# Expert slots worked out for groups of four and two blocks, and three of eight chunks of the last sum moved to ScalarE and GpSimd

## The chip, the cores and the metric

The kernel runs on one core of a Trainium2 chip. The metric is the device time of one execution in microseconds. A core has TensorE (matrix products, called PE in the rows, its weight loads PEld), VectorE (DVE), ScalarE (ACT), GpSimd (POOL) and SyncE (SP, which here only issues DMAs).

## The reference

One layer of a gated transformer on x of 16 blocks by 128 tokens by 128 features: an attention whose raw scores are smoothed by a 3x3 kernel made from a context, and then a mixture of 32 experts, of which each token takes two. The change touches the routing and the last sum of the second part:

```python
logits = xt @ gate_w + gate_b
probs = jax.nn.softmax(logits, axis=-1)
top_w, top_i = jax.lax.top_k(probs, K)                  # K = 2
w = top_w / jnp.sum(top_w, axis=-1, keepdims=True)
flat_e = top_i.reshape(-1)
oh = jax.nn.one_hot(flat_e, E, dtype=jnp.int32)         # E = 32
pos_all = jnp.cumsum(oh, axis=0) - 1
pos = jnp.take_along_axis(pos_all, flat_e[:, None], axis=1)[:, 0]
valid = pos < C
...
y_flat = ye[flat_e, jnp.minimum(pos, C - 1)] * valid[:, None].astype(x.dtype)
y = (y_flat.reshape(T, K, D) * w[..., None]).sum(axis=1)
...
x = x + jnp.tanh(g_ffn[0]) * ffn(_layernorm(x))
```

A token's slot at its expert is the number of earlier choices of the same expert, so the slots of one block of 128 tokens need the counts of all blocks ahead of it.

## The kernel before

**Stages.** A context stage (to about 70 us in the profiled execution), sixteen attention blocks, the routing, 32 experts in four turns of eight, and the last sum. Rows of tokens go to the experts through a buffer in HBM: GpSimd's indirect DMAs (`scatter_rows`, L470) write each block's normalised rows, once per choice, to the slot held in `qi`, and SyncE loads them back tile by tile once all are written. The experts' results go to `ys_d` by indirect DMAs of the same kind and come back as `yg`.

**Attention steps.** `run_causal` (L294) gives every engine the same walk over c = 0 to 91; b = c // 4 is the step, hg = c % 4 the group of heads in it. Steps 0 to 15 hold a block's attention, and the later steps of the walk finish what lags behind: block n gets its residual sum x1 in step n + 3 (L922 on VectorE, then statistics, the deviation on GpSimd in `deviation`, and `normalise`), its transposed rows in step n + 4 and its 32 gate scores in step n + 5 (`logits`). From step 16 on there is no attention left, only this lag. Each engine executes its own list strictly in order, and waits on semaphores at the places written in it.

**Routing, by pairs of blocks.** For two blocks n and n + 1 (n even), three pieces follow:
- `choose` (L505), in two halves: the first finds the best expert of each token (step n + 6, hg 1), the second masks it and finds the second best (step n + 7, hg 1), then adds both to the counts `cnt`. Every operation in it waits for the one before (`link`).
- `add_counts` (L477) on GpSimd at the head of step n + 8: two additions to the running sum `csum`.
- `places` on TensorE (L555; step n + 8, hg 1): the counts ahead of each token by two products, and `place` on VectorE (L535; step n + 8, hg 2): six small operations that end with `qi` (L552).

Then `scatter_rows` on GpSimd, four indirect DMAs (two blocks, two choices), at the end of step n + 9, and for the last pair after the walk. The order on GpSimd within a step is: running sums, products for the next block (`products`, needed by TensorE in the same step), the band's values, `deviation` of b - 3, the copy of the rows of b - 4 (`keep_rows`), the bias (`add_projb`), scatters.

**The last sum.** The output's 16 blocks are eight chunks of two. SyncE issues eight loads of `yg`, in order. VectorE waits for each chunk and runs four scalar_tensor_tensor operations (L1145 twice, L1149 twice: x1 + first expert's row times its weight, then plus the second's). Stores of even chunks are issued by SyncE, of odd chunks by ScalarE (`store`, L289).

Of the kernel before, what the change touches and what calls it, by code (L numbers as in the profile page):

```python
# [10 lines left out]
ALU = mybir.AluOpType  # L11
# [39 lines left out]
ROOM = 9000  # L51
EPS = 1e-5
# [28 lines left out]
def program(nc, a, out, xs_d, ys_d, kern_d, kd, qd):  # L81
    ctx = ExitStack()
    with ctx:
# [69 lines left out]
        def in_room(way, shape):  # L153
# [37 lines left out]
               for u in range(2)]  # L191
# [18 lines left out]
        lg, rank = sb("lg", [128, 4, E]), sb("rank", [128, 2, E])  # L210
# [3 lines left out]
        r1 = sb("r1", [128, 2, 2, E])  # L214
# [26 lines left out]
        names = ("st_kd c_pos c_posps c_place st_xs st_bg dest_ready c_o4 c_o4sb ld_first ld_hist ld_const ld_x ld_mask st_kern ld_taps st_zero zeros_ready st_out dve pool_init "  # L241
# [4 lines left out]
                 "xnT_ps xnT_sb qkv_sb s_kept "  # L246
# [139 lines left out]
        def _(sp):  # L386
# [90 lines left out]
        def add_counts(pool, n):  # L477

            pool.wait_ge(s["c_cnt"], n + 1)
# [21 lines left out]
        def logits(dve, n, u):  # L501
            dve.wait_ge(s["c_lg"], n + 1)
            dve.tensor_tensor(lg[:, n % 4 if isinstance(n, int) else u, :], bank[7][:, 2 * D:2 * D + E], gate_b[:], ALU.add).then_inc(s["c_lgsb"], 1)

        def choose(dve, n, k):  # L505

            two = bass.ds(n, 2)
            at = n % 4 if isinstance(n, int) else 0
            lg2 = lg[:, at:at + 2, :]
            links = [n * 4 + 4 * k]  # L510
# [6 lines left out]
            if k:  # L517
                link(dve.scalar_tensor_tensor(lg2, oh[:, 0, two, :], -BIG, lg2, ALU.mult, ALU.add))
            else:
                dve.wait_ge(s["c_lgsb"], n + 2)  # L520
            link(dve.tensor_reduce(top[:, k, two], lg2, AX.X, ALU.max))
            for u in range(2):
                ins = dve.scalar_tensor_tensor(rank[:, u, :], lg[:, at + u, :], top[:, k, bass.ds(n + u, 1)], down[:], ALU.is_ge, ALU.mult)
            link(ins)
            link(dve.tensor_reduce(left[:, k, two], rank[:], AX.X, ALU.max))
            chosen = dve.tensor_tensor(oh[:, k, two, :], down[:].rearrange("p (o e) -> p o e", o=1).broadcast_to([128, 2, E]),
                                       left[:, k, two].rearrange("p (b o) -> p b o", o=1).broadcast_to([128, 2, E]), ALU.is_equal)
            if k == 0:
                link(chosen)
            else:  # L530
                chosen.then_inc(s["c_chosen"], 2)
                dve.wait_ge(s["c_chosen"], n + 2)
                dve.tensor_tensor(cnt[:, two, :], oh[:, 0, two, :], oh[:, 1, two, :], ALU.add).then_inc(s["c_cnt"], 2)

        def place(dve, n):  # L535

            two = slice(n, n + 2)
            links = [n // 2 * 5]
# [6 lines left out]
            dve.wait_ge(s["c_posps"], n // 2 + 1)  # L545
            before_them = bank[0][:, 0:2 * E].rearrange("p (o b e) -> p o b e", o=1, e=E).broadcast_to([128, 2, 2, E])
            link(dve.tensor_tensor(r1[:], oh[:, :, two, :], before_them, ALU.mult))
# [935 lines left out]
```

## Time and profile before

| | us |
|---|---|
| median of three runs | 397.07 (395.23 to 398.08) |
| the profiled execution | 398.23 |
| its span, first to last instruction | 396.0 |
| VectorE busy | 258.6 |
| TensorE busy | 304.7 |
| GpSimd busy | 175.3 |
| ScalarE busy | 213.8 |

The profiled execution is 1.16 us above the median, and 2.2 us of it lie outside its span. Busy shares are means over stages with different limits; a stage is read from its own windows. The granted clock of TensorE is 1.00 at 2.4 GHz and 0.50 at 1.2 GHz, the two levels that it has.

### The profile page before, as it was taken

How to read it: one execution, taken by the hardware profiler on the slowest of the kernel's cores; microseconds unless marked ns; L12 is line 12 of the kernel's file. 1: busy time of each engine (PE TensorE's matmuls, PEld its weight loads, DVE VectorE, ACT ScalarE, POOL GpSimd, SP SyncE). 2: the span in 40 equal slices, each digit the busy share in tenths (PEclk: the TensorE clock that was granted, in tenths of full speed). 3: DMA queues.
4: the chain of work that ended last, by engine and by line, in shares of the span. 5: the costliest groups of instructions: out<-in, count | busy, mean ns of one | idle time of the engine just before them, and what ended most of it. 6: DMA issues, size and time to landing. Idle time of an engine off the chain costs nothing.

```text
span 396.0 us, 7914 instructions
## 1 busy us (share of the span) xinstructions
PE 304.7 (77%) x2173; PEld 223.8 (57%) x2173; DVE 258.6 (65%) x979; ACT 213.8 (54%) x672; POOL 175.3 (44%) x335
## 2 busy tenths in 40 slices
PE   2749799799999987897878979831019999999910
PEld 1528555456556655564555656521009999999900
DVE  0999754777788888998979757764302444444337
ACT  1048555588778877768767568800013455554400
POOL 3025500444344445537386362856530544555420
PEclk9969878999999999999999889975557999999975
DMA  7798854375542211123221120001123989895137
GB/s 213 194 316 253 293 218 118 108 197 164 169 133 81 60 47 45 35 59 88 62 87 31 31 88 2 28 13 34 36 70 99 282 284 299 275 308 164 40 117 221
DMA packets 61542, 53.09 MB, mean 134 GB/s; under 512 B 8159, under 2 KB 50063, under 8 KB 61327
## 3 DMA queue, kind: packets, MB, share of 16 engines
q1 hardware_dynamic: 56814, 46.70, 39.3%
q0 software_dynamic: 2304, 4.74, 3.5%
q10 hardware_dynamic: 2384, 1.18, 1.1%
q8 instruction: 17, 0.28, 0.3%
q14 instruction: 23, 0.19, 0.1%
HBM read 34.63 MB, written 16.81 MB: 130 GB/s over the span
## 4 chain that ended last, share of the span: by engine, by line
PE 44%; DVE 21%; POOL 8%; DMA 8%; ACT 7%; issue 7%; SPq 4%; DVEq 1%; ACTq 0%; POOLq 0%
PE bank L1391 9%; PE bank L1399 9%; PE bank L1213 6%; PE bank L1278 5%; POOL xs_d L474 5%; DVE room L932 4%; ACT p L700 3%; PE bank L1232 2%; DMA kd<-pre 2%; PE bank L1301 2%; DVE pre L898 2%; ACT room L682 2%; PE bank L1212 2%; DVE room L935 2%; DMA histb<-in_histb 2%
## 5 line engine op out<-in xcount | busy, mean ns | idle before, releaser
L700 ACT ACTIVATE p<-bank,room 128x128 f32<-128x128 f32 x256 | 73.3, 371 | 20.6 <-DVE room L935 19.4
L1213 PE MATMUL bank<-eh_all,pre 128*128 128x512 f32 x128 | 66.6, 602 | 0.0
L815 ACT ACTIVATE room<-bank,b 128x154 f32<-128x154 f32 x128 | 39.3, 391 | 44.4 <-PE bank L1391 44.4
L671 POOL DMA_INDIRECT ys_d<-eh_all,dest x40 | 38.4, 960 | 50.2 <-DVE eh_all L1118 49.6
L932 DVE TENSOR_REDUCE room<-bank 128x4 f32<-128x512 f32 x64 | 44.1, 689 | 12.4 <-PE bank L1213 12.1
L694 ACT ACTIVATE pT<-bank 128x512 f32<-128x512 f32 x64 | 38.3, 598 | 24.2 <-PE bank L1219 22.7
L1219 PEld LDWEIGHTS bank<-ident,p 128*128 128x128 f32 x256 | 32.1, 142 | 33.7 <-issue 32.0
L1391 PE MATMUL bank<-room,w1r 128*128 128x154 f32 (+1 forms) x256 | 40.9, 305 | 0.0
L1399 PE MATMUL bank<-room,w2r 128*128 128x154 f32 x256 | 39.2, 296 | 0.0
L1232 PE MATMUL bank<-pT,vflat 128*32 128x128 f32 x512 | 27.3, 285 | 15.5 <-ACT room L719 15.0
L1219 PE MATMUL bank<-ident,p 128*128 128x128 f32 x256 | 38.5, 273 | 0.0
L1391 PEld LDWEIGHTS bank<-room,w1r 128*128 128x128 f32 x256 | 36.7, 199 | 0.0
L592 POOL TENSOR_TENSOR room<-vflat,room 128x128 f32<-128x128 f32 x16 | 6.6, 410 | 65.0 <-ACT room L704 65.0
L1399 PEld LDWEIGHTS bank<-room,w2r 128*128 128x128 f32 x256 | 35.3, 192 | 0.0
L1122 DVE TENSOR_SCALAR eh_all<-bank,b 128x154 f32<-128x154 f32 x32 | 12.1, 378 | 26.5 <-PE bank L1399 26.5
L572 POOL TENSOR_TENSOR pre<-room,pre 128x128 f32<-128x128 f32 (+1 forms) x64 | 26.5, 444 | 0.0
L1213 PEld LDWEIGHTS bank<-eh_all,pre 128*128 128x128 f32 x128 | 25.0, 196 | 2.5 <-issue 0.3
L1212 PE MATMUL bank<-near_b,ident_b 128*128 128x512 bf16 x64 | 24.9, 390 | 1.5 <-ACT p L700 1.1
L1232 PEld LDWEIGHTS bank<-pT,vflat 128*32 128x32 f32 x512 | 10.1, 108 | 27.2 <-ACT room L719 19.0
L568 POOL TENSOR_TENSOR room<-headmask,room 128x320 f32<-128x320 f32 x16 | 12.0, 751 | 22.6 <-DVE room L909 12.1
L630 POOL COPY eh_all<-room 128x256 f32 x16 | 8.8, 580 | 28.6 <-ACT room L741 28.5
L1118 DVE COPY eh_all<-bank 128x128 f32<-128x128 f32 x40 | 11.5, 289 | 14.6 <-PE bank L1278 14.6
(208 smaller groups left out, 631.6 us busy)
## 6 DMA issues: line engine op xcount, KB each, us to landing
w1r<-in_w SPq DMA_DIRECT2D x32, 256.0 KB, 4.5
w2r<-in_w SPq DMA_DIRECT2D x32, 256.0 KB, 4.4
kd<-pre SPq DMA_DIRECT2D x12, 256.0 KB, 3.6
eh_all<-kd SPq DMA_DIRECT2D x64, 48.0 KB
pre<-qd SPq DMA_DIRECT2D x64, 48.0 KB
xs_d<-in_c_bg SPq DMA_DIRECT2D x1, 2580.0 KB, 11.4
x<-xs_d SPq DMA_DIRECT2D x40, 64.5 KB, 3.2
ys_d<-zeros SPq DMA_DIRECT2D x8, 256.0 KB, 3.1
```

The lines of the kernel that those rows point to most:

```text
L572: ins = pool.tensor_tensor(prod[:, lag, 1 + lag:T + 1], qflat[:, b * ROW + 1 + lag:(b + 1) * ROW], kflat[:, b * ROW + 1:(b + 1) * ROW - la ...
L671: pool.indirect_dma_start(ys_d, bass.IndirectOffsetOnAxis(ap=dest[:, g:g + 1], axis=0), yrow[g % RING], None).then_inc(st_ys[g % RING], 16)
L694: act.activation(pT[hg % 2][:].rearrange("p h t -> p (h t)"), bank[4 + hg % 2][:], ACT.Copy).then_inc(s["c_pT"], 1)
L700: ins = act.activation(p[hg % 2][:, hh, :], bank[2 + hg % 2][:, hh * T:(hh + 1) * T], ACT.Exp, bias=nm[u][:, h:h + 1])
L815: ins = act.activation(he[u % 2][:, c, :], bank[2 * (u % 2) + c // 2][:, (c % 2) * CAP:(c % 2 + 1) * CAP], ACT.Gelu, bias=b1[:, e, c:c + 1])
L932: dve.tensor_reduce(nraw[:, hs], bank[2 + hg % 2][:].rearrange("p (h t) -> p h t", h=GHEADS), AX.X, ALU.max, negate=True).then_inc(s["dve_ ...
L1212: pe.matmul(bank[2 + hg % 2][:], ident_b[:], near_b[:].rearrange("p h t -> p (h t)"), start=True, stop=False)
L1213: pe.matmul(bank[2 + hg % 2][:], qs[u][:, hg, :], kbd[u][:, :, hg, :], start=False, stop=True).then_inc(s["c_conv"], 1)
L1219: ins = pe.transpose(bank[4 + hg % 2][:, hh * T:(hh + 1) * T], p[hg % 2][:, hh, :], ident[:])
L1232: ins = pe.matmul(bank[6][32 * hh:32 * hh + 32, g * T:(g + 1) * T], vflat[:, first:first + 32], pT[g % 2][:, hh, :], start=True, stop=True)
L1391: ins = pe.matmul(bank[2 * (u % 2) + c // 2][:, (c % 2) * CAP:(c % 2 + 1) * CAP], w1r[:, u, c * 128:c * 128 + 128], xeT[:, bass.ds(e * STR ...
L1399: ins = pe.matmul(bank[4 + u % 2][:, 0:CAP], w2r[:, u, c, :], he[u % 2][:, c, :], start=c == 0, stop=c == FC - 1)
```

## The change

Three tables (`GROUPS`, `CHOICE`, `PLACE`) replace the rule by pairs. The sixteen blocks form groups of 4, 4, 2, 2, 2 and 2. The two halves of a group's choice stand in the steps of `CHOICE`, its slots in the step and head group of `PLACE` (TensorE's part one head group earlier), and `SCATTER` says which blocks' rows go out at the end of which step. For a group of four the comparison and the ranking, one operation per block before, are two operations over all four blocks. From block 12 on (`LONG`) VectorE makes the running sums itself, right behind the choice. Semaphores that count groups now count one per group; a few of the branch that doesn't run here share other semaphores.

In the last sum, chunks 1, 3 and 5 (`SIDE`) are scaled by their weights in place by ScalarE and added by GpSimd, two additions of 256 elements each; VectorE keeps the other five. ScalarE issues the odd chunks' stores behind all of its scaling.

```diff
+GROUPS = [(0, 4), (4, 4), (8, 2), (10, 2), (12, 2), (14, 2)]
+CHOICE = [(8, 9), (12, 13), (14, 15), (16, 16), (18, 18), (20, 20)]
+PLACE = [(10, 2), (14, 2), (16, 2), (17, 2), (18, 3), (20, 3)]
+SCATTER = {10: (0,), 11: (1,), 12: (2,), 13: (3,), 14: (4, 5), 15: (6, 7), 16: (8, 9), 17: (10, 11), 19: (12, 13), 21: (14, 15)}
+LONG = 12
+SIDE = (1, 3, 5)
...
-        def scatter_rows(pool, n):
-            pool.wait_ge(s["c_place"], n + 2)
-            for m in (n, n + 1):
+        def scatter_rows(pool, ns):
+            pool.wait_ge(s["c_place"], 1 + max(g for g, (n, w) in enumerate(GROUPS) if n in ns or n < ns[0]))
+            pool.wait_ge(s["c_xcopy"], ns[-1] + 1)
+            for m in ns:
...
+            link(dve.tensor_reduce(top[:, k, these], lgs, AX.X, ALU.max))
+            if w == 4:
+                link(dve.tensor_tensor(rank[:], lgs, top[:, k, these].rearrange("p (b o) -> p b o", o=1).broadcast_to(wide), ALU.is_ge))
+                link(dve.tensor_tensor(rank[:], rank[:], levels, ALU.mult))
...
+            dve.tensor_tensor(cnt[:, these, :], oh[:, 0, these, :], oh[:, 1, these, :], ALU.add).then_inc(s["c_cnt"], 1)
+            if n >= LONG:
+                dve.wait_ge(s["c_cnt"], g + 1)
+                for m in range(n, min(n + w, B - 1)):
+                    dve.wait_ge(s["c_csum"], m + 1)
+                    dve.tensor_tensor(csum[:, m + 1, :], csum[:, m, :], cnt[:, m, :], ALU.add).then_inc(s["c_csum"], 1)
...
-                if u == 0 and there(b - 8, B):
-                    for n in (b - 8, b - 7):
-                        add_counts(pool, n)
+                for g, (n, w) in enumerate(GROUPS):
+                    if n < LONG and PLACE[g][0] == b:
+                        for m in range(n, n + w):
+                            add_counts(pool, m)
...
-                if u == 1 and there(b - 9, B):
-                    if b == 9:
+                if b in SCATTER:
+                    if b == min(SCATTER):
                         pool.wait_ge(s["st_bg"], 16)
-                    scatter_rows(pool, b - 9)
+                    scatter_rows(pool, SCATTER[b])
...
-            scatter_rows(pool, B - 2)
...
+            for i, c in enumerate(SIDE):
+                two = slice(c * NY, (c + 1) * NY)
+                pool.wait_ge(s["scaled"], 2 * i + 1)
+                pool.tensor_tensor(x1[:, two, :], x1[:, two, :], yg[:, 0, two, :], ALU.add).then_inc(s["side_x"], 1)
+                pool.wait_ge(s["scaled"], 2 * i + 2)
+                pool.wait_ge(s["side_x"], i + 1)
+                pool.tensor_tensor(xn[:, two, 0:D], x1[:, two, :], yg[:, 1, two, :], ALU.add).then_inc(s["side_y"], 1)
...
+            act.wait_ge(s["wt_ready"], 1)
+            for c in SIDE:
+                act.wait_ge(ld_yg[c], 16)
+                for k in range(2):
+                    for n in range(c * NY, (c + 1) * NY):
+                        ins = act.activation(yg[:, k, n, :], yg[:, k, n, :], ACT.Copy, scale=wt[:, k, n:n + 1])
+                    ins.then_inc(s["scaled"], 1)
...
-                if hg == 1 and u == 0 and there(b - 6, B):
-                    choose(dve, b - 6, 0)
-                if hg == 1 and u == 1 and there(b - 7, B):
-                    choose(dve, b - 7, 1)
-                if hg == 2 and u == 0 and there(b - 8, B):
-                    place(dve, b - 8)
+                for g in range(len(GROUPS)):
+                    for k in range(2):
+                        if hg == 1 and CHOICE[g][k] == b:
+                            choose(dve, g, k)
+                    if PLACE[g] == (b, hg):
+                        place(dve, g)
...
+            for c in range(B // NY):
+                if c in SIDE:
+                    continue
+                dve.wait_ge(ld_yg[c], 16)
```

**VectorE, the first half of a choice.** Before, in step 6 and every second step after it, behind the statistics of the block (`mv`):

```order
L491 BN_AGGR mv<-st 128x2
L521 TENSOR_REDUCE top<-lg 128x2
L523 SCALAR_TENSOR_TENSOR rank<-lg,top,down 128x32 x2
L525 TENSOR_REDUCE left<-rank 128x2
L526 TENSOR_TENSOR oh<-down,left 128x64
L932 TENSOR_REDUCE room<-bank 128x4
```

After, in steps 8 and 12 (the two-block form above stays for the last four groups):

```order
L502 BN_AGGR mv<-st 128x2
L534 TENSOR_REDUCE top<-lg 128x4
L536 TENSOR_TENSOR rank<-lg,top 128x128
L537 TENSOR_TENSOR rank<-rank,down 128x128
L542 TENSOR_REDUCE left<-rank 128x4
L543 TENSOR_TENSOR oh<-down,left 128x128
L975 TENSOR_REDUCE room<-bank 128x4
```

Four blocks now pass in five operations of twice the width, and steps 6, 7 and 11 hold no such rows.

**GpSimd, the lag behind attention.** Before, from the bias of block 15 in step 16 to the second of the remaining sets of scatters (`xs_d`), with the deviations of blocks 14 and 15 (`var`, `rs`) and the running sums (`csum`):

```order
L563 TENSOR_TENSOR x<-x,projb 128x128
L462 TENSOR_TENSOR var<-mv,eps 128x1
L464 TENSOR_TENSOR rs<-var,eps 128x1
L468 COPY xr<-xn 128x128
L474 DMA xs_d<-xn,qi 9216x129
...
L481 TENSOR_TENSOR csum<-csum,cnt 128x32 x2
L462 TENSOR_TENSOR var<-mv,eps 128x1
L464 TENSOR_TENSOR rs<-var,eps 128x1
L468 COPY xr<-xn 128x128 x2
L474 DMA xs_d<-xn,qi 9216x129
```

After, from the same bias:

```order
L587 TENSOR_TENSOR x<-x,projb 128x128
L485 DMA xs_d<-xn,qi 9216x129
...
L492 TENSOR_TENSOR csum<-csum,cnt 128x32 x2
L472 TENSOR_TENSOR var<-mv,eps 128x1
L474 TENSOR_TENSOR rs<-var,eps 128x1
L478 COPY xr<-xn 128x128
L485 DMA xs_d<-xn,qi 9216x129
...
L472 TENSOR_TENSOR var<-mv,eps 128x1
L474 TENSOR_TENSOR rs<-var,eps 128x1
L478 COPY xr<-xn 128x128 x2
L485 DMA xs_d<-xn,qi 9216x129
```

The first set has moved ahead of the deviation of block 14, the second ahead of that of block 15, and no running sum stands behind the second set or later.

## Rows read from the trace of the kernel before

**Rows 1.** The page, chain that ended last, shares of the span by engine

```profile
PE 44%; DVE 21%; POOL 8%; DMA 8%; ACT 7%; issue 7%; SPq 4%; DVEq 1%; ACTq 0%; POOLq 0%
```

**Rows 2.** Windows, steps 5 to 13: length, busy us (instructions), PEclk, DMA share, GB/s

```profile
125.03:135.38 10.35, 10.24 (x82) 6.46 (x81) 9.12 (x31) 8.60 (x29) 5.26 (x13) 1.00 0.22 60
135.38:146.82 11.44, 10.25 (x82) 6.47 (x81) 10.06 (x37) 8.63 (x29) 5.24 (x13) 1.00 0.17 47
146.82:159.07 12.25, 10.25 (x82) 6.47 (x81) 10.66 (x39) 8.59 (x29) 5.70 (x15) 1.00 0.17 51
159.07:170.87 11.80, 10.66 (x85) 6.61 (x84) 10.90 (x42) 8.32 (x27) 5.36 (x13) 1.00 0.20 58
170.87:182.94 12.07, 9.89 (x81) 6.40 (x80) 9.80 (x38) 8.97 (x32) 7.57 (x15) 1.00 0.23 67
182.94:194.99 12.05, 10.82 (x86) 6.76 (x85) 11.43 (x43) 8.41 (x27) 7.50 (x18) 1.00 0.18 52
194.99:206.78 11.79, 9.72 (x80) 6.22 (x79) 9.50 (x39) 8.90 (x32) 7.29 (x14) 1.00 0.26 73
206.78:219.39 12.61, 10.75 (x83) 7.12 (x82) 11.94 (x42) 8.38 (x29) 7.72 (x19) 0.92 0.18 54
219.39:233.56 14.17, 12.15 (x82) 7.79 (x81) 9.70 (x38) 8.83 (x31) 8.15 (x16) 0.86 0.21 66
```

**Rows 3.** Groups by line: line engine op, shapes xcount | busy us, mean ns | idle before

```profile
L568 POOL TENSOR_TENSOR room<-headmask,room 128x320 f32<-128x320 f32 x16 | 12.0, 751 | 22.6 <-DVE room L909 12.1 <-PE bank L1200 10.1
L523 DVE SCALAR_TENSOR_TENSOR rank<-lg,top,down 128x32 f32<-128x32 f32 x32 | 6.8, 252 | 0.6
L741 ACT ACTIVATE room<-pre 128x256 f32 x16 | 5.7, 408 | 1.9 <-DVE pre L1016 1.4
L526 DVE TENSOR_TENSOR oh<-down,left 128x64 bf16<-128x64 f32 x16 | 4.6, 288 | 1.1
L525 DVE TENSOR_REDUCE left<-rank 128x2 f32<-128x64 f32 x16 | 3.5, 220 | 0.5
L548 DVE TENSOR_REDUCE pos<-r 128x4 f32<-128x128 f32 x8 | 2.3, 286 | 0.3
```

**Rows 4.** Timeline, GpSimd and VectorE in steps 9 and 13: start us, us, operation

```profile
174.01 0.41 POOL L592 TENSOR_TENSOR room<-room 128x128 f32<-128x128 f32 x1
...
174.00 1.30 DVE L898 SCALAR_TENSOR_TENSOR room<-room,taps 128x128 f32<-128x128 f32 x3
...
228.10 0.87 DVE L898 SCALAR_TENSOR_TENSOR room<-room,taps 128x128 f32<-128x128 f32 x3
```

**Rows 5.** Timeline of GpSimd, scatters behind attention: first of each set, and the last

```profile
263.98 1.07 POOL L474 DMA_INDIRECT xs_d<-xn,qi  x1 [0.15 <-issue]
...
272.43 1.05 POOL L474 DMA_INDIRECT xs_d<-xn,qi  x1 [1.31 <-DVE qi L552]
...
279.75 0.98 POOL L474 DMA_INDIRECT xs_d<-xn,qi  x1 [1.81 <-DVE qi L552]
...
286.93 0.99 POOL L474 DMA_INDIRECT xs_d<-xn,qi  x1 [1.74 <-DVE qi L552]
...
290.75 0.96 POOL L474 DMA_INDIRECT xs_d<-xr,qi  x1 [0.30 <-issue]
```

**Rows 6.** Timeline of VectorE behind attention: normalising (L495) and the end of slots (L552)

```profile
260.77 0.16 DVE L552 SCALAR_TENSOR_TENSOR qi<-code,q 128x4 int32<-128x4 f32 x1
...
270.41 0.35 DVE L495 TENSOR_SCALAR xn<-x,mv,rs 128x128 f32<-128x128 f32 x1 [3.92 <-POOL rs L464]
...
271.98 0.16 DVE L552 SCALAR_TENSOR_TENSOR qi<-code,q 128x4 int32<-128x4 f32 x1
```

**Rows 7.** Timeline of VectorE, last sum: the two waits for DMA, and the last row

```profile
384.51 0.61 DVE L1145 SCALAR_TENSOR_TENSOR x<-pre,wt,x 128x128 f32<-128x128 f32 x2 [4.83 <-DMA pre<-ys_d]
...
389.46 0.61 DVE L1145 SCALAR_TENSOR_TENSOR x<-pre,wt,x 128x128 f32<-128x128 f32 x2 [0.67 <-DMA pre<-ys_d]
...
393.14 0.60 DVE L1149 SCALAR_TENSOR_TENSOR xn<-pre,wt,x 128x128 f32<-128x128 f32 x2
```

More of the change, by code:

```diff
@@ L502, in logits, with choose @@
             dve.wait_ge(s["c_lg"], n + 1)
[L503 to L510, printed above, removed]
+            dve.tensor_tensor(lg[:, n % 8, :], bank[7][:, 2 * D:2 * D + E], gate_b[:], ALU.add).then_inc(s["c_lgsb"], 1)
+        def choose(dve, g, k):
+            n, w = GROUPS[g]
+            these = slice(n, n + w)
+            lgs = lg[:, n % 8:n % 8 + w, :]
+            wide = [128, w, E]
+            levels = down[:].rearrange("p (o e) -> p o e", o=1).broadcast_to(wide)
+            links = [LINKS[g] + k * (5 if w == 4 else 4)]
             def link(ins):
@@ L517, in choose @@
             if k:
-                link(dve.scalar_tensor_tensor(lg2, oh[:, 0, two, :], -BIG, lg2, ALU.mult, ALU.add))
+                link(dve.scalar_tensor_tensor(lgs, oh[:, 0, these, :], -BIG, lgs, ALU.mult, ALU.add))
             else:
[L520 to L527, printed above, removed]
+                dve.wait_ge(s["c_lgsb"], n + w)
+            link(dve.tensor_reduce(top[:, k, these], lgs, AX.X, ALU.max))
+            if w == 4:
+                link(dve.tensor_tensor(rank[:], lgs, top[:, k, these].rearrange("p (b o) -> p b o", o=1).broadcast_to(wide), ALU.is_ge))
+                link(dve.tensor_tensor(rank[:], rank[:], levels, ALU.mult))
+            else:
+                for u in range(w):
+                    ins = dve.scalar_tensor_tensor(rank[:, u, :], lg[:, n % 8 + u, :], top[:, k, n + u:n + u + 1], down[:], ALU.is_ge, ALU.mult)
+                link(ins)
@@ L528, in choose @@
+            link(dve.tensor_reduce(left[:, k, these], rank[:, 0:w, :], AX.X, ALU.max))
+            chosen = dve.tensor_tensor(oh[:, k, these, :], levels, left[:, k, these].rearrange("p (b o) -> p b o", o=1).broadcast_to(wide),
+                                       ALU.is_equal)
             if k == 0:
                 link(chosen)
[L530 to L533, printed above, removed]
@@ L540, in link, with place @@
+        def place(dve, g):
+            n, w = GROUPS[g]
+            these = slice(n, n + w)
+            links = [g * 5]
             def link(ins):
@@ L551, in place @@
[L551 to L559 removed]
+            dve.wait_ge(s["c_posps"], g + 1)
@@ L1189, in pe_any @@
                     gate(pe, i * 2 + u, u)
-            for n in range(0, B, 2):
-                places(pe, n)
+            for g in range(len(GROUPS)):
+                places(pe, g)
         def pe_causal(pe):
@@ L1249, in step @@
                     transpose_rows(pe, b - 4, u)
-                if hg == 1 and u == 0 and there(b - 8, B):
-                    if there(b - 2, B):
-                        pe.wait_ge(s["c_o"], b - 1)
-                    places(pe, b - 8)
+                for g in range(len(GROUPS)):
+                    if PLACE[g] == (b, hg + 1):
+                        if there(b - 2, B):
+                            pe.wait_ge(s["c_o"], b - 1)
+                        places(pe, g)
                 if hg == 3 and there(b - 1, B):
```

109 lines of the change are left out of this document (59 added, 50 removed).

## The prediction

> **What bounds the kernel now.** I read the chain of work that ended last first [rows 1]: TensorE holds 44% of it, VectorE 21%, GpSimd 8%. No engine bounds the whole span, so I went by stages. The change touches three of them: the sixteen attention steps, the tail of the routing between the last attention step and the first expert, and the last sum.
>
> In the **attention stage** I cut the trace at the starts of VectorE's L922, one per step (its window is called by the step's b) [rows 2]. Step 5 has no choice of experts and no slots, and lasts 10.35 us with TensorE busy 10.24 of it: that is the floor, set by the ring TensorE, VectorE, ScalarE. Each step with routing work lies above it. Step 6 (first half of a choice) is 1.09 longer, step 7 (second half) 1.90, step 8 (first half and slots) 1.45, step 9 1.72, step 10 1.70, step 11 1.44, step 12 2.26, step 13 3.82. The reader is to see that VectorE's work adds to the step nearly one for one: the first half of a choice for two rows is a reduction of 0.22, two comparisons of 0.25, a reduction of 0.22 and one operation of 0.29 [rows 3], 1.23 us, and step 6 grows by 1.09. Slots for two rows cost 0.36 (step 8 less step 6) to 0.61 (step 10 less step 6). Steps 12 and 13 carry something else: their granted clock is 0.92 and 0.86, a stretch at the lower of TensorE's two levels (1.2 GHz instead of 2.4). Against the means of steps 8 and 10 (12, 1.58) and 9 and 11 (13, also 1.58) that costs 0.68 and 2.24.
>
> In the **tail** GpSimd is the path: its indirect DMAs to xs_d go out in sets of four, and after attention four sets remain, starting at 263.98, 272.43, 279.75 and 286.93; the last single one starts at 290.75 [rows 5]. Within a set they follow each other 1.27 us apart (290.75 less 286.93 is three of them), so a set holds the engine 4.8. The other 2.4 to 3.6 us between sets are waits for VectorE's slots (qi, L552). The first experts wait for the last of these writes.
>
> In the **last sum** VectorE takes eight chunks of four operations, 1.05 us each, first as the chunks land (384.51), then after a last wait for the DMA at 389.46 without a gap to 393.74 [rows 7]. So four chunks stand behind that wait.
>
> **The change, part by part.**
>
> Attention. Before, five first halves (b = 6, 8, 10, 12, 14), five second halves (7, 9, 11, 13, 15) and four sets of slots (8, 10, 12, 14) lie in it. After, first halves at 8, 12 (four rows) and 14 (two), second halves at 9, 13 (four) and 15 (two), slots at 10 and 14 (four). A four-row first half is five operations over 128 elements. The nearest rows are 0.286 (a reduction of 128) and 0.288 (64 elements) [rows 3], so about 1.45 against 1.23 for two rows; below, it cannot be cheaper than the two-row one, and above, it cannot exceed twice that. I take 1.3 times, since one dependent operation is added and each is twice as wide. By excess over 10.35: steps 6, 7 and 11 go to 0; 8 and 12 to 1.09 x 1.3 = 1.4; 9 and 13 to the mean second half (1.90, 1.72, 1.44: 1.7) x 1.3 = 2.2; 10 to 0.5 x 1.3 = 0.65; 14 gains 0.15 for wider slots; 15 stays. Before, steps 6 to 13 sum to 15.38; after, to 7.85, and 0.15 comes back at 14: 7.4 saved if no stretch at half clock recurs. Before, these cost 0.68 + 2.24 = 2.9; steps 9, 12 and 13 still hold TensorE up, so I take half of it as recurring: **5.9 us saved** (4.5 if all recurs, 7.4 if none; at the price of a two-row half 1.8 more, at twice it 4.4 less).
>
> GpSimd in these steps: the scatters of rows 0 to 3 move to one pair per step (b = 10 to 13), and the one at step 10 now waits for slots of the same step, with the products for the next block queued behind it, which TensorE needs two groups later. GpSimd is busy 5.3 us in a step without scatters [rows 2]; two scatters make it 7.8 of 10.4, so this wait is covered. Were it not, each microsecond of it would be a microsecond of step 11.
>
> The four running sums at steps 10 and 14 (two before) lie beside other engines' work for the same reason. The two last groups' running sums move to VectorE, three additions; that takes them out of GpSimd's queue, where they stood behind a set of scatters.
>
> Tail, by the same clock as before. The first set now goes at step 16, ahead of the deviation of row 14, as soon as its slots are there: L552 at 260.77, and a set starts 0.45 after it (271.98 to 272.43) [rows 5, 6]: 261.2 instead of 263.98. It ends at 266.0. Queued behind it are the running sums and the deviation that VectorE's normalising waits for; before, that came 1.6 after a set's end (268.8 to 270.41) [rows 6], so 267.6. Slots follow 1.57 later (270.41 to 271.98), second set at 269.6, end 274.4. Next normalising about 1.1 later, as the two sums ahead of it are gone (1.6 at most), slots 1.57 on, third set at 277.6, end 282.4. The fourth needs two further halves of a choice on VectorE (1.2 and 1.7), one running sum, TensorE and the slots' 1.57 after the third's: at about 283.2, so it starts at 283.7 and its last DMA at 287.5, 3.2 before 290.75. A wait that I have left out makes it less: **3.0 us saved** (2 to 4).
>
> Last sum. VectorE keeps chunks 0, 2, 4, 6 and 7; behind 389.46 stand three instead of four: 1.05 less. ScalarE scales chunks 1, 3, 5 with four operations each, between 0.2 and 0.41 (0.408 is 256 elements) [rows 3], GpSimd adds twice 256 elements, at most 0.75 (320 elements take 0.751), I take 0.65. Chunk 5 had landed by 390.52, where VectorE goes on to it without a wait (389.46 and one chunk) [rows 7]; ScalarE ends by 392.2 and GpSimd by 392.9, just before VectorE. ScalarE's stores of chunks 1, 3, 5 and 7 are now queued behind all its scaling; they would have to go out together, and the last one still waits for VectorE's chunk 7.
> What it costs is VectorE's speed beside GpSimd. Three of its two-input operations take 0.87 us beside an indirect DMA and 1.30 beside GpSimd's multiply of two tiles [rows 4]: 0.43 lost per 0.8 of GpSimd's tile work. Some 2 us of additions fall behind 389.46, of which about half meets VectorE: 0.5 lost. **0.5 us saved** (0.8 lost to 1.2 saved).
> The Trainium skill, page SBUF — State Buffer, section on the two separate sides, says that VectorE's operations with two SBUF inputs and GpSimd's operations take a shared port pair as an exclusive lock, each for its whole instruction. This trace agrees (0.87 against 1.30). Taken literally for all three additions it is the second rival below.
>
> Renamed semaphores and wider score buffers cost nothing: no instruction is added for them.
>
> **Sum.** 5.9 + 3.0 + 0.5 = 9.4 us. The profiled execution took 398.23 us (span 396.0), the median of the runs shown is 397.07. From the profiled one that is 388.8; from the median 387.7, which I forecast.
>
> **The rivals.**
> First: the attention steps do not follow VectorE. TensorE is busy 9.7 to 10.8 us in steps 6 to 12 [rows 2]; if the excess of steps 8 to 13 is mostly its own, the saved work becomes idle time. For it: TensorE's busy share; against it: step 6 after step 5, 1.09 longer with TensorE unchanged at 10.25. Attention would then give 1.3 and the whole 4.8: 392.3.
> Second: the last sum gives back. If all three additions of chunks 3 and 5 behind 389.46 stop VectorE for 0.65 each, it ends at 389.46 + 3.15 + 1.95 = 394.6 instead of 393.74, 0.8 later: 389.0. For it: rows 4; against it: only half of the multiply's time was lost there.
> Third: no stretch at half clock is left in attention and the tail gives its 3.2 and the sum its 1.05: 7.4 + 3.2 + 1.0 = 11.6, so 385.5. For it: steps 6 to 11 ran at 1.00 with idle time in TensorE; against it: steps 9 and 13 become longer on VectorE.
> Fourth, on the other side: longer four-row halves bring the half clock into every step with routing work. Step 13 paid 2.24 for it. Six steps (8, 9, 10, 12, 13, 14) at that price are 13.4 against the 1.45 in my sum, 12 us more: 399.7. It decides against the change from the fifth such stretch on. For it: rows 2, step 13; against it: steps 7 to 11 with the same waits kept 1.00.
>
> **How the numbers follow.** The forecast holds 0.55, the first rival 0.10, the second 0.20, the third 0.12, the fourth 0.03. The range reaches from 384.5, a little beyond the third, to 392.3, the first. One per cent is 4 us, about what a measurement of this kernel can tell: faster than 393.1 is all but the fourth and the far end of the first, 0.93; within 1% 0.05; slower 0.02.
>
> **What would show it.** After, windows between the starts of the gated sum onto x1 should be near 10.4 for steps 6, 7 and 11, near 11.8 for 8 and 12, 12.5 for 9, 11 for 10. Steps 6 and 7 still above 11 would refute the first term. Four sets of scatters should start about 8.4, 8.0 and 6.1 apart, the last 3 us closer to the last attention step. The last sum should show VectorE's final operation about 3.7 after its last DMA wait. I am wrong if GpSimd's wait at step 10 shows up as TensorE waiting for the band products, or if TensorE's granted clock falls in more than two steps.

## The result, and the profile after

The changed kernel takes **394.63 us** (393.44 to 395.83, 8 runs) against 397.81 us (395.23 to 399.53) of the kernel before beside it: ratio **0.992** (95% interval 0.9892 to 0.9949). About 3 us were gained where 9.4 were forecast, and 394.63 lies outside the range of 384.5 to 392.3. The profiled execution took 394.91 us with a span of 393.1; the one of before took 398.23 us with a span of 396.0. In runs 2, 3 and 7 below one execution each counts as slow, and the medians given there hold it; without it they are 399.70, 391.93 and 391.74 us.

I cut both traces at the same four marks: the start of VectorE's gated sum onto x1 in steps 5 and 16 (L922, now L965), the start of GpSimd's last scatter to xs_d, and the end of its last scatter to ys_d. Differences of these times give a table by stage (us):

| stage | before | after | difference | forecast |
|---|---|---|---|---|
| up to step 5 | 125.03 | 123.88 | -1.15 | 0 |
| steps 5 to 15 | 129.95 | 130.35 | +0.40 | -5.9 |
| step 16 to the last scatter to xs_d | 35.77 | 31.52 | -4.25 | -3.0 |
| from there to the end of the last scatter to ys_d | 89.58 | 88.70 | -0.88 | 0 |
| from there to the end of the span | 15.70 | 18.63 | +2.93 | -0.5 |
| span | 396.04 | 393.08 | -2.96 | -9.4 |

So the tail gave more than was forecast, attention gave nothing, and the last sum lost nearly three microseconds. TensorE's share of the chain that ended last went from 44% [rows 1] to 52%:

```profile
PE 52%; DVE 18%; ACT 9%; POOL 7%; issue 6%; DMA 5%; SPq 0%; DVEq 0%; ACTq 0%; POOLq 0%
```

**Attention.** The windows of steps 5 to 14 of the kernel after, with the columns of [rows 2] (length, busy time of TensorE, its weight loads, VectorE, ScalarE, GpSimd, granted clock, DMA share, GB/s):

```profile
123.88:134.23 10.35, 10.24 (x82) 6.46 (x81) 9.12 (x31) 8.60 (x29) 5.26 (x13) 1.00 0.23 60
134.23:144.59 10.36, 10.25 (x82) 6.48 (x81) 9.13 (x32) 8.59 (x29) 5.25 (x13) 1.00 0.21 58
144.59:154.94 10.35, 10.24 (x82) 6.46 (x81) 9.12 (x32) 8.60 (x29) 5.26 (x13) 1.00 0.20 57
154.94:167.25 12.31, 10.41 (x81) 6.81 (x80) 10.41 (x37) 8.59 (x29) 5.25 (x13) 0.94 0.18 53
167.25:181.63 14.38, 12.26 (x82) 7.81 (x81) 10.32 (x39) 8.59 (x29) 6.38 (x17) 0.86 0.15 43
181.63:193.28 11.65, 11.54 (x85) 7.10 (x84) 9.69 (x37) 8.31 (x27) 3.78 (x9) 0.94 0.17 50
193.28:206.18 12.90, 11.38 (x94) 7.00 (x92) 11.81 (x31) 9.09 (x33) 10.74 (x22) 1.00 0.26 77
206.18:218.10 11.92, 9.34 (x75) 6.03 (x68) 11.16 (x37) 8.43 (x29) 7.29 (x15) 0.96 0.20 57
218.10:232.55 14.45, 12.32 (x82) 7.82 (x81) 9.99 (x38) 8.58 (x29) 8.24 (x19) 0.85 0.20 55
232.55:244.37 11.82, 11.63 (x85) 7.04 (x84) 8.29 (x34) 8.59 (x29) 4.84 (x10) 0.93 0.04 12
```

Steps 6 and 7 are the floor, as forecast. But the granted clock is under 1.00 in six steps (8, 9, 10, 12, 13, 14), where it was so in three before: four stretches at 1.2 GHz of some 3.4 us each, two before. And step 11 takes 12.90 instead of 10.35. Its cause stands in GpSimd's timeline (start us, us, line and operation, in brackets the idle time before it):

```profile
188.67 0.50 POOL L587 TENSOR_TENSOR x<-x,projb 128x128 f32<-128x128 f32 x1
192.36 1.20 POOL L485 DMA_INDIRECT xs_d<-xn,qi  x1 [3.18 <-issue]
...
194.86 0.74 POOL L592 TENSOR_TENSOR room<-headmask,room 128x320 f32<-128x320 f32 x1
195.55 1.65 POOL L596 TENSOR_TENSOR pre<-room,pre 128x128 f32<-128x128 f32 x4
```

and in VectorE's timeline of the same microseconds:

```profile
194.89 2.41 DVE L939 TENSOR_SCALAR room<-room,taps 128x128 f32<-128x128 f32 x3
```

GpSimd stood 3.18 us ahead of the first scatter of step 10, whose slots VectorE had not yet made (L575 ends at 191.44); the products for the next block (L592, L596) are queued behind it, start at 194.86, and run beside VectorE's three query taps, which take 2.41 us here and 0.68 in step 8. From there the delay goes on through ScalarE, whose exponentials wait for VectorE, to TensorE's one wait of over half a microsecond in step 11:

```profile
198.58 1.15 ACT L734 ACTIVATE p<-bank,room 128x128 f32<-128x128 f32 x4 [1.79 <-DVE room L978]
...
200.20 1.10 PE L1247 MATMUL bank<-pre,room 128*96 128x130 f32 x8 [1.46 <-ACT xcT L749]
```

What ends TensorE's wait is ScalarE's copy `xcT` (L749), queued behind these exponentials; GpSimd's products had been ready since 197.20.

**Tail.** The first scatter of each set, and the last one, in the kernel after (answering to [rows 5]):

```profile
260.05 1.07 POOL L485 DMA_INDIRECT xs_d<-xn,qi  x1 [1.29 <-DVE qi L575]
...
268.35 1.05 POOL L485 DMA_INDIRECT xs_d<-xn,qi  x1 [1.73 <-DVE qi L575]
...
276.05 1.05 POOL L485 DMA_INDIRECT xs_d<-xn,qi  x1 [1.24 <-DVE qi L575]
...
281.96 0.96 POOL L485 DMA_INDIRECT xs_d<-xn,qi  x1 [1.07 <-DVE qi L575]
...
285.75 0.96 POOL L485 DMA_INDIRECT xs_d<-xr,qi  x1 [0.30 <-issue]
```

The sets are 8.30, 7.70 and 5.91 us apart; the forecast had 8.4, 8.0 and 6.1.

**Last sum.** VectorE from its last wait for the DMA on, in its timeline (answering to [rows 7]):

```profile
383.65 0.88 DVE L1192 SCALAR_TENSOR_TENSOR x<-pre,wt,x 128x128 f32<-128x128 f32 x2 [0.74 <-DMA pre<-ys_d]
384.46 1.55 DVE L1196 SCALAR_TENSOR_TENSOR xn<-pre,wt,x 128x128 f32<-128x128 f32 x2
385.93 1.07 DVE L1192 SCALAR_TENSOR_TENSOR x<-pre,wt,x 128x128 f32<-128x128 f32 x2
...
387.98 0.60 DVE L1196 SCALAR_TENSOR_TENSOR xn<-pre,wt,x 128x128 f32<-128x128 f32 x2
```

SyncE's waits at the program's close, from its list of waits (engine, line, what it waited for, us in total, times, longest):

```profile
SPq L90 <- DMA out<-xn: 2.5, 1, 2.5
SPq L90 <- PEq L90: 2.4, 1, 2.4
```

From the end of the last scatter to ys_d to VectorE's last operation it was 13.4 us before (380.33 to 393.75) and is 14.1 after (374.45 to 388.58), 0.7 later. Behind its last wait for the DMA VectorE took 4.29 us for four chunks before and 4.93 for three now; at the pace of before three take 3.2, so 1.7 us were lost beside GpSimd's additions (the three slow pairs take 0.88, 1.55 and 1.07 us for 0.60), more than the chunk it no longer has. The other 2.2 us lie behind VectorE: the close waits 2.4 us, against this row of the same list before:

```profile
SPq L83 <- PEq L83: 0.2, 1, 0.2
```

The row names TensorE's sequencer, which had long been done. The records of the trace that are not counted as busy time name the engine: GpSimd's last record ahead of the closing semaphores is in both kernels a DRAIN at the program's end, and these semaphores follow its end. In us from the start of the span:

| kernel | GpSimd's last operation ends | its DRAIN ends | behind it | SyncE has seen the last store |
|---|---|---|---|---|
| before | 380.33 (scatter) | 386.30 | 5.97 | 395.81 |
| after | 386.85 (addition, L709) | 392.84 | 5.98 | 390.63 |

In both profiles the drain ends six microseconds after GpSimd's last operation. Before it lay beside the last sum; the split gave GpSimd its last addition 3.8 us before the last store landed, and the end of the program waits for the rest.

### The profile page after: what moved, and what is told of

The parts are those of the page before. It is cut to its first block, busy times and chain, and to the rows that moved or that the text cites. A ratio compares the mean times of both kernels' runs of the same rounds, so it can differ in the third digit from the quotient of the medians.

```text
span 393.1 us, 7855 instructions
## 1 busy us (share of the span) xinstructions
PE 308.0 (78%) x2169; PEld 225.5 (57%) x2169; DVE 255.4 (65%) x934; ACT 217.5 (55%) x684; POOL 179.4 (46%) x337
## 4 chain that ended last, share of the span: by engine, by line
PE 52%; DVE 18%; ACT 9%; POOL 7%; issue 6%; DMA 5%; SPq 0%; DVEq 0%; ACTq 0%; POOLq 0%
PE bank L1440 9%; PE bank L1448 9%; PE bank L1260 8%; PE bank L1327 5%; DVE room L975 5%; POOL xs_d L485 4%; ACT p L734 4%; PE bank L1279 3%; PE bank L1259 2%; ACT room L716 2%; PE bank L1266 2%; PE bank L1350 2%; DVE room L978 2%; ACT room L753 2%; PE bank L1309 2%
## 5 line engine op out<-in xcount | busy, mean ns | idle before, releaser
L1260 PE MATMUL bank<-eh_all,pre 128*128 128x512 f32 x128 | 68.6, 619 | 0.0
L1440 PE MATMUL bank<-room,w1r 128*128 128x154 f32 (+1 forms) x256 | 40.0, 300 | 0.0
L1440 PEld LDWEIGHTS bank<-room,w1r 128*128 128x128 f32 x256 | 35.9, 195 | 0.0
L596 POOL TENSOR_TENSOR pre<-room,pre 128x128 f32<-128x128 f32 (+1 forms) x64 | 26.0, 438 | 0.0
L592 POOL TENSOR_TENSOR room<-headmask,room 128x320 f32<-128x320 f32 x16 | 12.2, 762 | 23.6 <-ACT pre L801 13.4
L485 POOL DMA_INDIRECT xs_d<-xn,qi x16 | 16.4, 1028 | 13.2 <-DVE qi L575 7.5
```

Source lines behind the costliest of these rows:

```text
L485: pool.indirect_dma_start(xs_d, bass.IndirectOffsetOnAxis(ap=qi[:, k, m:m + 1], axis=0), rows[:, m, :], None).then_inc(s["st_xs"], 16)
L1260: pe.matmul(bank[2 + hg % 2][:], qs[u][:, hg, :], kbd[u][:, :, hg, :], start=False, stop=True).then_inc(s["c_conv"], 1)
L1440: ins = pe.matmul(bank[2 * (u % 2) + c // 2][:, (c % 2) * CAP:(c % 2 + 1) * CAP], w1r[:, u, c * 128:c * 128 + 128], xeT[:, bass.ds(e * STR ...
```

## The experiments

My theory after the two traces had three parts: the split loses 2.9 us through GpSimd's drain and the port it shares with VectorE; the scatter in step 10 costs step 11 some 2 us; and the half clock takes back what the groups of four save in VectorE's work. The rivals: the slow close is not the split's, the losses hide each other, and the steps are as long as VectorE's chain whatever the clock.

**1. The slots by groups alone.**

```
-SIDE = (1, 3, 5)
+SIDE = ()
```

> The changed kernel with all eight chunks of the last sum on VectorE again, so the slots by groups alone. Theory A (what the last sum lost, it lost by the split: VectorE finishes 0.7 us later after the last scatter of rows, 15.09 against 14.37 us, and the program closes 4.5 us after VectorE's last operation instead of 2.3): the span behind the last scatter of rows is 16.7 us again instead of 19.6, and the time is 394.6 - 2.9 = 391.7 us, 0.984 of before. Theory B (the 2.3 us at the close have nothing to do with the split): only VectorE's 0.7 us come back, 393.9 us, and the profile still shows SyncE waiting 2.4 us at the close. Theory of the forecast (the split gains 0.5 us): 395.1 us.

Measured: 391.24 us, 0.9889 of before (0.9849 to 0.993); the time is theory A's, the ratio a little weaker, since before took 396.21 us beside it. From the last scatter to ys_d to the end it takes 15.63 us, as before the change (15.70), and SyncE's wait at the close, in the same list, is back at 0.2 us:

```profile
SPq L90 <- PEq L90: 0.2, 1, 0.2
```

**2. The split alone, on the kernel before.**

```
+SIDE = (1, 3, 5)
...
+            for c in SIDE:
+                act.wait_ge(ld_yg[c], 16)
...
+                pool.tensor_tensor(x1[:, two, :], x1[:, two, :], yg[:, 0, two, :], ALU.add).then_inc(s["side_x"], 1)
...
+                if c in SIDE:
+                    continue
```

> The kernel before with nothing but the split of the last sum (chunks 1, 3 and 5 scaled by ScalarE and added by GpSimd), slots by pairs as before. Theory A (the split itself loses some 3 us): 397.8 + 2.9 = 400.7 us, 1.007 of before. Theory B (the split costs VectorE's 0.7 us alone, the close is another matter): 398.5 us. Theory of the forecast: 397.3 us. The steps of attention should be as before, 10.35 to 14.2 us each, with the half clock in the steps in which it fell before.

Measured: 399.74 us, 1.0075 of before (1.0038 to 1.0111). The wait at the close is 2.7 us, the stage behind the last scatter 18.54 us. By the stages of the profiles the split loses 3.0 us with groups (18.63 against 15.63) and 2.8 with pairs (18.54 against 15.70), as theory A has it. By the times beside before, run 2 agrees (0.75%, 3.0 us), while run 1 gives back 0.3% (0.992 to 0.9889, 1.2 us) with intervals that overlap.

**3. The first scatters a step later.**

```
-SCATTER = {10: (0,), 11: (1,), 12: (2,), 13: (3,), ...
+SCATTER = {11: (0,), 12: (1,), 13: (2, 3), ...
```

> The changed kernel with the first scatters of rows a step later: block 0 at the end of step 11, block 1 at the end of step 12, blocks 2 and 3 at the end of step 13; nothing else moves. Theory A (step 11 took 12.90 us instead of 10.4 since GpSimd waited 3.2 us in step 10 for the slots of group 0 with block 12's band products queued behind that wait, and they then ran beside VectorE's query taps): step 11 takes at most 11.0 us, and the time is 394.6 - 1.9 = 392.7 us. Theory B (what stands in step 11 goes on to the next steps, whose end TensorE and the half clock set): step 13, with two scatters, takes 1 to 2 us more, and the time stays at 394 to 395 us.

Measured: 392.24 us, 0.9907 of before (0.9876 to 0.9937). Against the changed kernel's 0.992 that settles nothing by itself, as the intervals overlap. The windows of steps 10 and 11 do:

```profile
179.74:192.17 12.43, 12.32 (x89) 7.48 (x87) 10.48 (x38) 8.30 (x27) 5.13 (x13) 0.95 0.18 54
192.17:202.75 10.58, 10.03 (x80) 6.31 (x80) 8.99 (x32) 8.71 (x32) 6.83 (x14) 1.00 0.24 68
```

Step 11 falls from 12.90 to 10.58 us. Part of it comes back in step 10; by how much is seen without half clock in run 8.

**4. TensorE filled, behind the wait.** In steps 8, 9, 12, 13:

```
+WARM = {8: 4, 9: 4, 12: 4, 13: 4}
...
+                    if hg == 3 and b in WARM:
+                        for _ in range(WARM[b]):
+                            pe.matmul(bank[7][:, 2 * D + E:], ident[:], kw2[:].rearrange("p k t -> p (k t)")[:, 0:4 * 128 - 2 * D - E],
+                                      start=True, stop=True)
                     pe.wait_ge(s["c_pT"], c - 2)
```

> The changed kernel with four more TensorE matmuls (fp32, 128x128 by 128x224, into unused columns of bank 7, read by nobody) in the fourth quarter of steps 8, 9, 12 and 13, ahead of its wait for the transposed probabilities, where TensorE stood idle 1.90, 2.12, 2.33 and 2.13 us. By the fp32 matmuls of 512 columns, 0.86 us apart, each takes some 0.38 us, so 1.5 us of each idle time are filled. Theory A (the half clock follows this idle time: it stood at 0.50 for some 3.4 us after each of the four): the granted clock stays at 1.00 through steps 8 to 14, these steps lose 1.5 to 2 us each where the half clock fell, and the time is 394.6 - 6 = 388 to 389 us. Theory B (the half clock comes from somewhere else, or the stretch it costs is hidden behind VectorE's chain): the clock still falls four times, or the steps keep their length within 0.5 us, and the time is 394 to 396 us.

Measured: 398.21 us, 1.0057 of before (1.0025 to 1.009), slower than either theory. I had the wrong wait: what TensorE stood for was the copy of bank 6 (c_o4sb), a few lines above, so the filler lay behind the idle time, on the path, as TensorE's timeline shows:

```profile
168.59 3.20 PE L1278 MATMUL bank<-kw,ident 128*128 128x224 f32 x8 [1.89 <-ACT room L754]
...
184.28 1.78 PE L1278 MATMUL bank<-kw,ident 128*128 128x224 f32 x8 [2.11 <-ACT room L754]
```

The miss taught something all the same. The idle times were still there, but the granted clock fell once (0.89 in step 8) and stood at 1.00 in steps 9 to 14; and steps 10 and 14, which had no filler, fell to these windows:

```profile
188.17:198.66 10.49, 10.39 (x84) 6.61 (x83) 9.68 (x37) 8.30 (x27) 3.77 (x9) 1.00 0.14 40
...
239.24:249.77 10.53, 10.36 (x84) 6.58 (x83) 8.27 (x34) 8.57 (x29) 4.82 (x10) 1.00 0.02 7
```

In the kernel after they took 11.65 and 11.82. So the half clock costs whole steps, and an idle time of 2 us alone does not decide whether it comes.

**5. The same filler ahead of that wait.**

```
+                    if hg == 3 and b in WARM:
...
                     g = (hg + 1) % 4
                     w = u if hg == 3 else 1 - u
                     if g == 0:
                         wait(pe, s["c_o4sb"], b)
```

> The changed kernel with the same four matmuls (fp32, 128x224, 0.43 us each, 1.78 us together in the run with the filler behind the wait) in steps 8, 9, 12 and 13, now ahead of TensorE's wait for the copy of bank 6, so that they lie in the idle time (1.90, 2.12, 2.33, 2.13 us) and not behind it. Theory A (the half clock behind these waits costs some 7 us: steps 9, 13 take 14.4 us instead of 12.3, steps 10, 14 take 11.7 and 11.8 instead of 10.5): granted clock 1.00 in steps 8 to 14, steps 8, 9, 10, 12, 13, 14 at 12.1, 12.3, 10.5, 11.8, 12.3, 10.5 us, and 394.6 - 7 = 387.6 us, 0.978 of before. Theory B (the steps are as long as VectorE's and ScalarE's chain makes them, the clock matters for TensorE alone): less than 2 us gained, 393 to 395 us.

Measured: 390.58 us, 0.9836 of before (0.9758 to 0.9915). The profiled execution (388.9 us) has no half clock in attention, and each step came out as theory A had it (windows of steps 8 to 14, without 11):

```profile
154.55:166.68 12.13, 11.76 (x90) 7.87 (x89) 10.41 (x37) 8.57 (x29) 5.25 (x13) 1.00 0.17 50
166.68:179.03 12.35, 11.75 (x90) 7.87 (x89) 10.32 (x38) 8.57 (x29) 6.37 (x17) 1.00 0.19 51
179.03:189.53 10.50, 10.40 (x84) 6.62 (x83) 9.68 (x38) 8.30 (x27) 3.78 (x9) 1.00 0.23 60
...
202.41:214.31 11.90, 10.85 (x84) 7.25 (x77) 11.15 (x36) 8.41 (x29) 7.28 (x15) 1.00 0.20 58
214.31:226.74 12.43, 11.81 (x90) 7.92 (x89) 10.01 (x39) 8.57 (x29) 7.96 (x19) 1.00 0.22 59
226.74:237.23 10.49, 10.31 (x84) 6.53 (x83) 8.23 (x34) 8.57 (x29) 5.15 (x11) 1.00 0.06 18
```

Steps 5 to 15 take 123.58 us instead of 130.35: the half clock cost 6.8 us there. The median gained less than the 7 us expected (0.992 to 0.9836 of before, 3.3 us): the other three executions took 390.38, 390.78 and 393.27 us. The last had a mean granted clock of 0.895, where the profiled one had 0.907, so filler in four steps does not seem to keep the half clock out of each execution. The two between had 0.907 as well; what kept them longer is not settled, as they have no trace.

**6. The split on the first two chunks.**

```
-SIDE = (1, 3, 5)
+SIDE = (0, 1)
```

> The changed kernel with chunks 0 and 1 of the last sum on ScalarE and GpSimd instead of 1, 3 and 5, so GpSimd's last addition ends some 3 to 4 us earlier. Theory A (the close waits for GpSimd's closing drain, which ended 5.98 us after GpSimd's last addition in each kernel with the split, 2.2 to 2.5 us after SyncE had seen the last store land): the drain ends before the last store, SyncE's wait at the close falls from 2.4 to 0.2 us, and the time is 394.6 - 2.4 = 392.2 us or a little less, 0.986 of before. Theory B (a split at all makes the close slow, by work that ScalarE and GpSimd did there): the wait of 2.4 us stays, 394 to 395 us.

Measured: 392.65 us, 0.9865 of before (0.9794 to 0.9935). GpSimd's last addition ends at 378.12, its drain at 384.10 (5.98 later), SyncE has seen the last store at 385.83, and the wait at the close is 0.2 us. The drain is the cause of the slow close, not the split as such. But VectorE loses by this split too: it ends 14.28 us after the last scatter to ys_d, where it took 13.35 in run 1. Its first wait lasts until chunk 2 has landed, there is no later one, and two pairs take 1.14 and 1.07 us for 0.60 beside GpSimd's additions.

**7. Slots by pairs in attention, the late groups as changed.**

```
-GROUPS = [(0, 4), (4, 4), (8, 2), (10, 2), (12, 2), (14, 2)]
+GROUPS = [(n, 2) for n in range(0, 16, 2)]     # SIDE = ()
```

> Slots by pairs in attention as before (choose at steps 6 to 13, slots at 8, 10, 12, 14), with only the last four pairs on the changed kernel's steps (slots at steps 16, 17, 18, 20, scatters at 16, 17, 19, 21, last counts on VectorE), and the last sum all on VectorE. Theory A (the gain without the split, 0.984 to 0.989 of before, is the tail's 4.25 us, and the groups of four gave nothing in attention): the same time as with slots by groups alone, 0.988 of before or 391.5 us by the spans of this chip. Theory B (half of the gain is that of the groups of four in steps 6 to 11): 393.5 us or more.

Measured: 393.22 us, 0.9895 of before (0.9813 to 0.9976), beside 0.9889 of run 1. The tail is 31.47 us, as with groups of four (31.50). So, as far as these times tell, the gain is the tail's (the interval of run 7 is 6.5 us wide); the groups of four add none that can be measured while the half clock falls as it likes (one stretch in this profile, three in that of run 1).

**8. Groups, later scatter, filler, no split.**

> Slots by groups, the last sum all on VectorE, the first scatters a step later (block 0 in step 11, block 1 in step 12, blocks 2 and 3 in step 13), and the filler matmuls ahead of the wait in steps 8, 9, 12 and 13. Theory A (the three losses are independent: 2.9 us of the split, 2 us of the scatter in step 10, the half clock of 3 to 7 us): 394.6 - 2.9 - 2 - 4 = 385.7 us, 0.973 of before. Theory B (the losses are one: what is saved in attention is waited for in the tail or at the scatters): not under 389 us.

Measured: **385.19 us** (385.02 to 386.22), 0.9687 of before (0.9616 to 0.9758). The losses are independent, theory A, though it comes so near by luck: its terms were 2.9 for the split, 2 for the scatter and 4 for the half clock, and the stages show 2.6 (18.63 against 15.99), 1.1 (below) and 6.8 (run 5). The windows of steps 10 and 11:

```profile
179.90:191.21 11.31, 11.20 (x88) 6.99 (x86) 10.51 (x38) 8.32 (x27) 5.15 (x13) 1.00 0.23 63
191.21:201.80 10.59, 10.04 (x80) 6.31 (x80) 9.00 (x32) 8.74 (x32) 6.83 (x14) 1.00 0.24 66
```

Beside run 5 (10.50 and 12.88) the later scatter takes 2.29 off step 11 and puts 0.81 onto step 10; with 0.38 more in step 14 it is worth 1.1 us (steps 5 to 15: 122.51 against 123.58).

**9. The kernel before with filler.**

```
+WARM = {6: 2, 7: 4, 8: 2, 9: 4, 10: 2, 11: 4, 12: 3, 13: 4}
```

> The kernel before with filler matmuls (fp32, 128x224, 0.43 us each) ahead of TensorE's wait for the copy of bank 6: four in steps 7, 9, 11 and 13 (idle 2.00, 2.18, 2.07, 2.02 us), two in steps 6, 8 and 10 (1.19, 1.14, 1.23), three in step 12 (1.86). Theory A (the half clock cost the kernel before some 3.9 us as well, in steps 12 to 14, and the filler takes just this away): no half clock in steps 6 to 15, these steps at 11.4, 11.9 to 12.1 in turn, step 14 at 10.5, steps 5 to 15 together 126 us instead of 129.95, and 397.1 - 3.5 = 393 to 394 us, 0.990 of before. Then the groups alone take off 126.1 - 123.6 = 2.5 us of attention once no half clock is left in either kernel. Theory B (only the changed kernel's longer pieces of VectorE bring the half clock, before had it by chance): no gain, 396 to 398 us.

Measured: 394.52 us, 0.9942 of before (0.99 to 0.9983). No half clock in its attention; steps 5 to 15 take 126.62 instead of 129.95, so it cost the kernel before 3.3 us. Step 13, which had carried most of it, takes 12.04 instead of 14.17, as long as step 11 (12.04):

```profile
218.15:230.19 12.04, 11.21 (x88) 7.61 (x87) 9.78 (x39) 8.87 (x32) 7.55 (x15) 1.00 0.23 68
```

Without half clock in either, groups of four save 126.62 - 123.58 = 3.0 us of attention, 4.1 with the later scatter.

**10. The copy of bank 6 ahead of the exponentials.** As run 8, without filler; in ScalarE's step, for AHEAD = (8, 9, 12, 13):

```
+                if hg == 2 and there(b - 1, B) and b in AHEAD:
+                    act.wait_ge(s["c_pv"], b * HG)
+                    wait(act, s["c_o4"], b - 1)
+                    act.activation(oT4, bank[6][:], ACT.Copy).then_inc(s["c_o4sb"], 1)
                 if there(c, B * HG):
                     act.wait_ge(s["c_nm"], c + 1)
...
-                if hg == 2 and there(b - 1, B):
+                if hg == 2 and there(b - 1, B) and b not in AHEAD:
```

> As the run with slots by groups, later scatter and filler, but without the filler; instead ScalarE copies bank 6 in the third quarter of steps 8, 9, 12 and 13 ahead of the exponentials of that quarter, which wait there 1.69 us for VectorE, and not behind them. Theory A (TensorE's idle time of some 2 us is this copy, queued behind exponentials that wait for VectorE's long piece of routing, and VectorE then waits 1.2 to 1.8 us for TensorE's transposed values): TensorE's wait goes, these steps fall from 12.1 to 12.4 us to 11.2 us, no half clock, and the time is 385.2 - 4 = 381 us, 0.960 of before. Theory B (VectorE's own work, 10 to 11.2 us in these steps, sets their length, and without filler the half clock comes back): 385 to 389 us.

Measured: **381.93 us** (380.15 to 384.3), 0.9634 of before (0.9563 to 0.9706), the fastest of all. In the kernel after ScalarE stood 1.69 us for VectorE with the copy (L753) queued behind, here from its timeline of step 8:

```profile
162.41 1.14 ACT L734 ACTIVATE p<-bank,room 128x128 f32<-128x128 f32 x4 [1.69 <-DVE room L978]
163.42 0.81 ACT L716 ACTIVATE room<-bank 32x128 f32<-32x128 f32 x3
164.26 0.60 ACT L753 ACTIVATE room<-bank 128x512 f32<-128x512 f32 x1
```

In run 10 it goes first (L733), in that idle time:

```profile
160.11 0.59 ACT L733 ACTIVATE room<-bank 128x512 f32<-128x512 f32 x1
161.90 1.15 ACT L739 ACTIVATE p<-bank,room 128x128 f32<-128x128 f32 x4 [1.20 <-DVE room L983]
```

TensorE's longest waits in steps 8 and 9 are now 0.92 and 1.15 us, no half clock falls in the profile's attention, and steps 8, 9, 12, 13 take 11.17, 11.39, 11.48 and 11.14 us. Steps 5 to 15 take 118.90, 3.6 less than in run 8. Above the floor of 10.35 these four steps held 7.4 us in run 8 and hold 3.8 here, so about half of what a piece of VectorE's routing cost a step was this queue on ScalarE. That the filler is gone is not the reason: in run 6, at full clock and without filler, steps 8, 12 and 13 took 12.12, 11.89 and 12.41 us, as with it in run 5.

## Why the prediction was wrong

- **Attention, "steps 9, 12 and 13 still hold TensorE up, so I take half of it as recurring": this step failed**, and it is the main miss. Half of 2.9 us is about one stretch at half clock; four came, and cost 6.8 (130.35 - 123.58, run 5): 5.3 of the 6.3 us by which attention missed. A stretch cost 1.7 us in either kernel (6.8 for four, 3.3 for two in run 9), so it was their number that was wrong. The fourth rival, half clock in all steps with routing work, was given 0.03; it came in the six steps of its list, at half its price per step. Its reason, the longer halves, is not shown: TensorE's waits in steps 8, 9, 12 and 13 are 1.90 to 2.33 us, and the kernel before had waits of 2.00, 2.18 and 2.07 in steps 7, 9 and 11 with no stretch behind them; runs 1 and 6 had three stretches and one with the same order of work in attention. What decides whether a stretch comes stays open.
- **Attention, "two scatters make it 7.8 of 10.4, so this wait is covered": failed.** A busy share says nothing on a wait in the middle of a queue. GpSimd was idle for 3.18 us and late for all that followed. The sign named for it, TensorE waiting for the band products, came in another form: the late products slowed VectorE's taps, and TensorE waited 1.46 us for ScalarE behind them. Cost: 1.1 us by run 8 against run 5.
- **Attention, the price of a four-row half** held to some 0.4 us a step. Without half clock the forecast stands at 129.95 - 7.4 = 122.55; run 8 has 122.51, so near by luck: its steps 8, 10, 11 and 12 are 1.1 us longer than forecast, and steps 9, 13 and 14 as much shorter, 0.8 of it in step 14. There the half clock of the kernel before had reached (granted clock 0.96; 11.53 us, 10.67 in run 9), which the 2.9 us leave out. Steps 8 and 12 were to take 11.8 and take 12.13 and 11.90 in run 5; 9 and 13 were to take 12.5 and take 12.35 and 12.43; step 10, forecast at 11.0, takes 10.50.
- **Attention follows VectorE** (against the first rival): right in steps 6 and 7, 10.36 and 10.35. But run 10 shows the way it goes: over ScalarE's queue, where moving one copy took 0.4 to 1.2 us off a step.
- **Tail**: mechanism right, size off; the term of 3.0 us (2 to 4) measured 4.25. Counted from the start of step 16, each set left 0.4 to 1.0 us earlier than forecast, the last at 31.52 instead of 32.5.
- **Last sum, "they would have to go out together, and the last one still waits for VectorE's chunk 7": failed.** The term ends with VectorE and the stores; GpSimd's closing drain stands in none of the views on which the prediction rests, and is 2.2 us of the loss (392.84 - 390.63). The rest is the term for VectorE beside GpSimd, taken as 0.5 us; it measured 1.7 (the second rival's 1.95 would have put VectorE's end 0.8 later; it was 0.7). The rule of the Trainium skill (SBUF — State Buffer, section on the two separate sides), that VectorE's operations with two SBUF inputs and GpSimd's take a shared port pair in turn, was nearer to the trace than my half of it.
- **Stages taken as unchanged** gave 2.0 us (-1.15 up to step 5, -0.88 in the experts). In the other kernels step 5 starts between 123.4 and 127.6, and the experts take 88.7 to 90.1 us, so this is no effect of the change that the runs show. The stages that the change touches gave 0.9 us between these two executions; that the whole comes near the 3.2 us of the medians is luck.

The sum: -1.15 + 0.40 - 4.25 - 0.88 + 2.93 = -2.95 us. Two good changes (tail, groups of four) were paid back by a half clock, a wait in the wrong queue and a drain.

## What to carry to other kernels

Give GpSimd no work near the end of a program without counting from its last operation to the end of its closing drain; here it was 2.2 of the 2.9 us that the split lost. A split must also pay for what the other engine loses beside GpSimd: with the drain out of the way (run 6) VectorE still ended 0.9 us later. When an engine gets one longer piece instead of two short ones, look at what stands in the queues of the engines that wait for it: a copy that needs nothing of the late result belongs ahead of the wait, and moving it (3.6 us) was worth more than the groups of four saved in attention (3.0). Where the granted clock falls in some steps, price it by a run that fills the idle time, in the kernel before as well, ahead of any forecast that has a share of it coming back.

## What was not expected of the hardware

- GpSimd's closing drain ended 5.97 or 5.98 us after its last operation in all twelve profiles, be that an indirect DMA or an addition.
- Stretches at half clock came four times in the changed kernel's profile, three times in run 1, once in run 6, all with the same order of work in attention; filler behind the idle time (run 4) left one. In 32 executions of the kernel before, the mean granted clock went from 0.907 in the fastest (393.38 us) to 0.889 in the slowest (398.70 us); it does not set the time alone, as another one at 0.907 took 396.02. Run 8, with filler, varied by 1.2 us.
- Three query taps with one tensor input each (L939) took 2.41 us beside 2.3 us of GpSimd's products and 0.67 in run 3, where the products came earlier: 1.7 us lost, where two-input operations lost 0.43 beside 0.8 us of GpSimd's work in [rows 4]. The Trainium skill (same page and section) names VectorE's fast modes beside its two-input operations as takers of the shared ports. The 2.41 us would fit that; in which mode the taps ran, no run shows.
